# Two 16-head attentions: scores in row tiles, a pipeline by batch, two rotating flip banks

## The edit

The unit becomes a whole batch with 16 heads, and the loop is unrolled. The mask is now periodic in 32 rows with four heads in each row tile, so four matmuls of depth 32 make the scores of a batch in four row tiles and four banks. v is kept with each head's 8 columns at their own place in a 32 wide tile (STEP = 40, so that slices at multiples of 32 place head j at columns 8j), and four heads are summed up in place, which makes the output transposed already; a second set of such matmuls with ones makes the row sums in the same layout. In stage 4 GpSimd subtracts the peak. ScalarE normalises x and copies q, k and v out of PSUM. The bias of v is folded once into the output bias (bo + Wo bv). All that is transposed or projected passes through banks FLIP and FLIP + 1 in turn, and the sum of a batch into x comes in the step of its output product.

```diff
-LANE = P // 4
+LANES = 4
+LANE = P // LANES
+STEP = LANE + DH
 def narrow_constants():
-    return (np.arange(D)[:, None] // DH == np.arange(H)[None, :]).astype(np.float32)
+    row = np.arange(P)[:, None] % LANE // DH
+    return (row == np.arange(LANES)[None, :]).astype(np.float32)
...
+        def flip_bank(*user):
+            return FLIP + place[user] % 2
...
             @block.gpsimd
...
+                def own_of(b):
+                    pool.wait_ge(drained, place["k", b // G] + 1)
+                    if b >= 2:
+                        pool.wait_ge(scored, b - 1)
+                    nc.gpsimd.tensor_tensor(own[:, b % 2, :, :],
+                                            kT[:, b % G, :].unsqueeze(1).to_broadcast([P, LANES, keys]),
+                                            t["lane_of"][:, :].unsqueeze(2).to_broadcast([P, LANES, keys]),
                                             ALU.mult).then_inc(own_ready, 1)
+                def lower(b):
+                    for u in range(2):
+                        pool.wait_ge(peak_ready, 2 * b + u + 1)
+                        part = p[:, b % 2, HU * u:HU * (u + 1), :]
+                        nc.gpsimd.tensor_tensor(
+                            part, part, peak[:, b % 2, HU * u:HU * (u + 1)].unsqueeze(2).to_broadcast([P, HU, keys]),
+                            ALU.subtract).then_inc(lowered, 1)
...
+                for b in range(BATCH):
+                    if b + 1 < BATCH:
+                        own_of(b + 1)
+                    if not cross:
+                        lower(b)
+                    g = b // G + 1
+                    if g < GROUPS and b % G == 0:
+                        rstd_of(g)
+                    if g < GROUPS and b % G == 2 and cross:
+                        bias_x(g)
             @block.scalar
...
+                for step in range(BATCH + 1):
+                    b, g = step - 1, step // G + 1
+                    if b >= 0:
+                        exp_of(b, 0)
+                    if step % G == 3 and g < GROUPS:
+                        keep_k(g)
+                    if b >= 0:
+                        keep_pT(b, 0)
+                    if step % G == 3 and g < GROUPS:
+                        keep_q(g)
+                    if b >= 0:
+                        exp_of(b, 1)
+                    if step % G == 1 and step < BATCH:
+                        keep_v(step // G)
+                    if b >= 0:
+                        keep_pT(b, 1)
+                    if step % G == 1 and g < GROUPS:
+                        xn_of(g)
+                    if step % G == 2 and g < GROUPS:
+                        keep_xnT(g)
             @block.vector
...
+                def head_outputs(b):
+                    dve.wait_ge(weighed, b + 1)
+                    nc.vector.reciprocal(inverse[:, :], bank[:, SUMS, B:B + T]).then_inc(inverse_ready, 1)
...
+                    nc.vector.tensor_tensor(oT[:, b % 2, :], bank[:, SUMS, A:A + T], inverse[:, :],
                                             ALU.mult).then_inc(o_ready, 1)
...
+                for step in range(BATCH + 3):
+                    g = step // G + 1
+                    if step < BATCH:
+                        soften(step)
+                    if step >= 3:
+                        add_to_x(step - 3)
+                    if 2 <= step < BATCH + 2:
+                        head_outputs(step - 2)
+                    if step % G == 0 and g < GROUPS:
+                        moments_of(g)
             @block.tensor
...
+                def scores_of(b):
+                    pe.wait_ge(drained, place["q", b // G] + 1)
+                    pe.wait_ge(own_ready, b + 1)
+                    if b:
+                        pe.wait_ge(scores_read, 2 * b)
+                    for r in range(LANES):
+                        rows = slice(LANE * r, LANE * (r + 1))
+                        last = nc.tensor.matmul(bank[:, SCORE + r, 0:LANES * keys],
+                                                qT[rows, b % G * T:(b % G + 1) * T],
+                                                own[rows, b % 2, :, :].rearrange("p j m -> p (j m)"), start=True,
+                                                stop=True, tile_position=(LANE * r, 0))
+                    last.then_inc(scored, 1)
...
+                def weigh(b):
...
+                    for at_column, of_lane in ((A, lambda r, j: v[0:keys, b % G, r, LANE * j:LANE * (j + 1)]),
+                                               (B, lambda r, j: ones[0:keys, LANE * j:LANE * (j + 1)])):
+                        for j in range(LANES):
+                            for r in range(LANES):
+                                last = nc.tensor.matmul(
+                                    bank[LANE * r:LANE * (r + 1), SUMS, at_column:at_column + T], of_lane(r, j),
+                                    pT[0:keys, b % 2, LANES * r + j, :], start=(j == 0), stop=(j == LANES - 1),
+                                    tile_position=(0, LANE * r))
+                    last.then_inc(weighed, 1)
...
+                for step in range(BATCH + 3):
+                    g = step // G + 1
+                    if step < BATCH:
+                        scores_of(step)
+                    if step % G == 3 and g < GROUPS:
+                        project_k(g)
+                    if 1 <= step <= BATCH:
+                        flip_p(step - 1, 0)
+                    if step >= 3:
+                        output_of(step - 3)
+                    if step % G == 3 and g < GROUPS:
+                        project_q(g)
+                    if 2 <= step < BATCH + 2:
+                        weigh(step - 2)
+                    if step % G == 1 and step < BATCH:
+                        project_v(step // G)
+                    if 1 <= step <= BATCH:
+                        flip_p(step - 1, 1)
+                    if step % G == 2 and g < GROUPS:
+                        flip_xn(g)
```

More of the change, by code:

```diff
@@ L748, in narrow_attention @@
+        xn = sbuf(s + "_xn", [P, G, D])
+        xnT = sbuf(s + "_xnT", [P, GT])
+        source = sbuf(s + "_ctxT", [P, GM]) if cross else xnT
         qT = sbuf(s + "_qT", [P, GT])
         kT = sbuf(s + "_kT", [P, G, keys])
[L750 to L754, removed]
-        oT = sbuf(s + "_oT", [P, 2, T])
@@ L767, in narrow_attention @@
[L767 to L775, removed]
+        own = sbuf(s + "_own", [P, 2, LANES, keys])
@@ new lines, in narrow_attention @@
+        p = sbuf(s + "_p", [P, 2, H, keys])
+        peak = sbuf(s + "_peak", [P, 2, H])
+        pT = sbuf(s + "_pT", [P, 2, H, T])
+        v = sbuf(s + "_v", [P, G, LANES, LANES * STEP])
+        ones = sbuf(s + "_ones", [P, LANES * STEP])
+        inverse = sbuf(s + "_inverse", [P, T])
+        oT = sbuf(s + "_oT", [P, 2, T])
+        bq_scaled = sbuf(s + "_bq_scaled", [P, 1])
+        bv_wide = sbuf(s + "_bv_spread", [P, D])
+        bo = sbuf(s + "_bo_folded", [P, D])
+        sem = core.plain_semaphore
@@ new lines, in narrow_attention @@
+        bo_ready = sem(s + "_bo_ready")
+        xn_ready = sem(s + "_xn_ready")
+        ctx_landed = sem(s + "_ctx_landed")
+        own_ready = sem(s + "_own_ready")
+        filled = sem(s + "_filled")
+        drained = sem(s + "_drained")
+        scored = sem(s + "_scored")
+        biased = sem(s + "_biased")
+        peak_ready = sem(s + "_peak_ready")
+        lowered = sem(s + "_lowered")
+        exp_ready = sem(s + "_exp_ready")
+        weighed = sem(s + "_weighed")
+        inverse_ready = sem(s + "_inverse_ready")
@@ L776, in narrow_attention, with take @@
+        o_ready = sem(s + "_o_ready")
+        out_done = sem(s + "_out_done")
+        x_biased = sem(s + "_x_biased")
+        x_ready = sem(s + "_x_ready")
         core.start_stage(w.landed[s], w.count[s])
         bank = core.bank
-        Q, K, V = SCORE, SCORE + 1, SCORE + 2
-        WEIGHED, TAIL = WORK, WORK + 1
-        OT, OUT = 0, D
+        SUMS, OUT = WORK, WORK + 1
+        A, B = 0, T
+        scores_read = lowered if cross else biased
+        place = {}
+        def take(*user):
+            place[user] = len(place)
@@ new lines, in narrow_attention @@
+        for user in ("xn", "k", "q"):
+            take(user, 0)
+        for step in range(BATCH + 1):
+            g = step // G + 1
+            if step % G == 3 and g < GROUPS:
+                take("k", g)
+            for part in range(2):
+                if step:
+                    take("p", step - 1, 2 * part)
+                    take("p", step - 1, 2 * part + 1)
+                if part == 0 and step % G == 3 and g < GROUPS:
+                    take("q", g)
+                if part == 0 and step % G == 1 and step < BATCH:
+                    take("v", step // G)
+            if step % G == 2 and g < GROUPS:
+                take("xn", g)
@@ L788, in _ @@
                 def _(sp):
-                    with sp.Fori(0, GROUPS) as i:
-                        sp.wait_ge(v_done, at(i, 1, 0))
```

(57 more changed lines are left out.)

355 lines of the change are left out of this document (180 added, 175 removed).

## What the kernel has to compute

```python
def _L0_xattn_ref(x1, x2, Wq, bq, Wk, bk, Wv, bv, Wo, bo):     # stage 2
    q = x1 @ Wq.T + bq
    k = x2 @ Wk.T + bk
    v = x2 @ Wv.T + bv
    ...
    scores = jnp.einsum('bhnd,bhmd->bhnm', q, k) * scale
    attn = jax.nn.softmax(scores, axis=-1)
    o = jnp.einsum('bhnm,bhmd->bhnd', attn, v)
    o = o.transpose(0, 2, 1, 3).reshape(b, n, DIM)
    return o @ Wo.T + bo

def _L1_attn_ref(x, Wqkv, Wout, Wpos, coeffs):                 # stage 4
    ...
    logits = jnp.einsum('bihd,bjhd->bhij', q, k) * scale + pos_bias[None]
    attn = jax.nn.softmax(logits, axis=-1)
    out = jnp.einsum('bhij,bjhd->bihd', attn, v).reshape(B, S, D)
    return jnp.einsum('bsd,ed->bse', out, Wout)

x = x + _L0_attn_ref(_layernorm(x), ...)
x = x + _L0_xattn_ref(_layernorm(x), ctx_1024, ...)
x = x + _L0_ffn_ref(_layernorm(x), ...)
x = x + _L1_attn_ref(_layernorm(x), ...)
x = x + _L1_xattn_ref(_layernorm(x), ctx_1024, ...)
x = x + _L1_ffn_ref(_layernorm(x), ...)
```

## Baseline

| what | us |
|---|---|
| median of 2 runs | 2149.91 |
| the profiled execution's own time | 2149.33 |
| its span in the profile | 2147.1 |
| PE, PEld, DVE busy | 1751.5, 1178.5, 1256.1 |
| ACT, POOL busy | 758.9, 558.4 |
| first to last score matmul (L962) | 456.5 to 1363.8, with stage 3 in between |

### One profiled run, no edit

The page is one execution under the profiler, slowest core; times in us unless marked ns, Lnnn a source line. Parts: engine busy times, 40 slices in busy tenths (PEclk is TensorE's granted clock), DMA queues, the critical chain, the costliest instruction groups (busy, mean ns, idle before and its releaser), DMA issues. The chain is left out here.

```text
span 2147.1 us, 32025 instructions
## 1 busy us (share of the span) xinstructions
PE 1751.5 (82%) x10645; PEld 1178.5 (55%) x10645; DVE 1256.1 (59%) x3003; ACT 758.9 (35%) x1335; POOL 558.4 (26%) x486
## 2 busy tenths in 40 slices
PE   4899998959999799994777877688889988947980
PEld 2555555546666477772444444456666666634570
DVE  2565666546666465653888788765555666565331
ACT  1222222235555333331444444344444444411240
POOL 1343444334343011102343344110000000034205
PEclk9999999989999899997999999899999999957995
DMA  3500000000000000000000000000000000002213
GB/s 99 169 5 5 5 5 5 6 6 6 6 6 0 1 0 0 0 0 20 1 0 0 0 0 0 4 1 3 3 3 3 3 3 3 1 1 80 78 45 93
DMA packets 55216, 35.85 MB, mean 17 GB/s; under 512 B 14004, under 2 KB 50686, under 8 KB 55038
## 3 DMA queue, kind: packets, MB, share of 16 engines
q1 hardware_dynamic: 53118, 31.01, 5.2%
q0 software_dynamic: 2048, 4.20, 0.7%
HBM read 23.64 MB, written 11.55 MB: 16 GB/s over the span
## 5 line engine op out<-in xcount | busy, mean ns | idle before, releaser
L799 POOL TENSOR_TENSOR s_own<-s_kT,w_s_head_of 128x616 f32<-128x616 f32 (+1 forms) x128 | 208.8, 1644 | 274.2 <-DVE s_kT L872 116.6
L700 PE MATMUL bank<-ident,s_p 128*77 128x128 f32 (+1 forms) x1536 | 208.7, 280 | 69.1 <-ACT s_p L677 37.2
L709 ACT COPY s_pT<-bank 77x512 f32<-77x512 f32 (+1 forms) x384 | 205.4, 584 | 140.7 <-PE bank L700 140.6
L700 PEld LDWEIGHTS bank<-ident,s_p 128*77 128x77 f32 (+1 forms) x1536 | 174.6, 147 | 131.7 <-issue 62.3
L962 PE MATMUL bank<-s_own,s_qT 128*128 128x308 f32 (+1 forms) x512 | 207.1, 529 | 23.4 <-POOL s_own L799 21.3
L677 ACT ACTIVATE s_p<-s_p 128x616 f32<-128x616 f32 (+1 forms) x192 | 159.7, 832 | 139.3 <-DVE s_p L667 121.3
L135 POOL TENSOR_TENSOR s_ln_variance<-s_ln_moments,ln_eps 128x4 f32<-128x4 f32 x56 | 11.2, 200 | 725.4 <-DVE s_ln_moments L129 725.4
L1609 PEld LDWEIGHTS bank<-s_v,s_pT 77*128 77x128 f32 x1024 | 123.7, 192 | 34.4 <-issue 18.1
L654 DVE TENSOR_REDUCE s_peak<-bank 128x8 f32<-128x616 f32 x128 | 101.6, 794 | 61.2 <-PE bank L962 53.2
L1130 ACT ACTIVATE s_hT<-bank,w_s_b 128x512 f32<-128x512 f32 x128 | 87.9, 687 | 139.6 <-PE bank L1243 138.1
L1582 PE MATMUL bank<-s_vo,s_ctxT 128*77 128x512 f32 x256 | 132.1, 597 | 5.4 <-ACT s_v L1487 5.4
(11 more groups left out here) (234 smaller groups left out, 3131.8 us busy)
## 6 DMA issues: line engine op xcount, KB each, us to landing
sorted_tokens<-s_rows SPq DMA_DIRECT2D x1, 3072.0 KB, 12.9
routed_tokens<-s_xnT SPq DMA_DIRECT2D x12, 256.0 KB, 2.3
s_ctxT<-ctxT SPq DMA_DIRECT2D x16, 154.0 KB, 2.2
w_s_gateup<-s_gateup SPq DMA_DIRECT2D x1, 2048.0 KB
out<-x_all SPq DMA_DIRECT2D x8, 256.0 KB, 2.6
lam_scratch<-s_soft SPq DMA_DIRECT2D x8, 128.0 KB, 1.7
s_lam<-lam_scratch SPq DMA_DIRECT2D x64, 16.0 KB, 1.7
w_s_w1T<-s_w1T SPq DMA_DIRECT2D x1, 1024.0 KB
```

The lines of the kernel that those rows point to most:

```text
L700: last = nc.tensor.transpose(self.core.bank[0:self.keys, FLIP + q % 2, j * T:(j + 1) * T], self.p[:, u % 2, 4 * (q % 2) + j, :], self.core ...
L709: self.nc.scalar.copy(self.pT[0:self.keys, u % 2, h:h + 4, :].rearrange("m h t -> m (h t)"), self.core.bank[0:self.keys, FLIP + q % 2, :]) ...
L799: nc.gpsimd.tensor_tensor(own[:, u % 2, :, :], kT[:, u // 2, :].unsqueeze(1).to_broadcast([P, HU, keys]), t["head_of"][:, h:h + HU].unsque ...
```

## Timing with the edit

Change in run time: -6.9%.

The changed kernel takes 2000.74 us (median of 2 runs, 2000.06 to 2001.41) against 2149.91 us before: a ratio of 0.9306, 95% interval 0.9266 to 0.9346, 149 us less. The profiled execution spans 1999.6 us against 2147.1 us.

What follows compares the result with a forecast made beforehand. VectorE was taken to set the second attention's step, TensorE's work the first's. 2150 - 132 (second attention) - 28 (first attention) = 1990 us, taken as 1995 us; range 1955 to 2055 us, faster by over 2% at 0.92.

Steps and rivals of the forecast that it cites:

- 132 us off stage 4: Second 16-head attention: 32 steps of 6.8 us and 12 us of filling and emptying make 230 us, from 362 us.
- 28 us off stage 2: First 16-head attention: 5.5 us a batch with waits, 176 us and 8 us of edges make 184 us, from 212 us.
- Row tiles: Second attention's scores: four row tiles in four banks stream together, about 1 us a batch instead of 2 x 1.88 us.
- VectorE sets the step, 6.8 us: Second attention: VectorE keeps 4.9 us and some 1.5 us of small work, 6.4 us; with some waiting 6.8 us.
- TensorE, put at 5.5 us: Second attention, a batch: scores about 1 us, weighing 1.8 to 2.6 us, flips behind it gone; TensorE ends near 5.5 us.
- The subtraction on GpSimd: Second attention: GpSimd subtracts twice a batch, about 2 us each; with one mask product 5.1 us.
- TensorE's 6.0 us a batch: First attention: TensorE's time before; less score time and flips, plus more weighing, gives about 5.0 us, 5.5 us with waits.
- row tiles in series: Milder adverse form: only the score row tiles run one after another; about 2055 us.
- The worst case: Row tiles in series, weighing matmuls at 0.1 us each, GpSimd's subtraction at 3 us: steps 11.5 and 7.5 us, 2185 us.

## Looking back

### Why the prediction was right, and where its steps were not

The forecast was 1995 us, in 1955 to 2055 us, by 132 us off stage 4 (the self attention with bias) and 28 us off stage 2 (the cross attention). Measured were 2000.74 us, and in the trace 120 and 28 us. The direction and the size were right. Several steps towards them were not.

**The main cause of the measured outcome is the new order: whole batches in a pipeline of several steps, in which the next group is prepared beside the batches instead of between them.** To it belong a mask product of a quarter of the size, the small work off VectorE, and projections made ahead. The forecast did not price it on its own. With the scores over 128 rows again and the subtraction back on VectorE, so with both large pieces of engine work undone, the kernel still ran at 0.9545 of the time before: 98 of the 149 us remained. There stage 4 had VectorE busy 270 of 296 us, against 303 of 379 us before: 33 us less work and 50 us less idle time. The traces place this gain. In stage 4 the last group, which prepares no next one, took 8.1 us a batch before and 8.0 us there; the other groups took 11.7 us and 8.7 us. In the kernel before, VectorE made no pass over scores for 7.4 us at such a boundary. With the k and q projections of the changed kernel moved back to the start of each group, it took 32 us more. How the rest divides between the smaller mask products, the copies and the normalisation moved to ScalarE and the fewer handovers was not measured; that stays open. As other parts did not add up, the 32 us need not be a plain share of the 98 us.

**Row tiles: the overlap was right, its place in the sum was too large.** The prediction took the scores of a batch from 3.76 to about 1 us; they take 1.14 us. It made this and the moved subtraction the substance of the gain in stage 4. With 128-row scores put back the kernel took 48 us more than the changed one, about a third of the gain.

**"VectorE sets the step, 6.8 us" failed.** This was the step of stage 4, VectorE's 6.4 us of work and some waiting. The sum of VectorE's work was about right (201 us busy in 32 steps is 6.3 us). But four batches take 30.8 us, 7.7 us a batch, and taking 0.65 us a batch off VectorE (a copy in place of the reciprocal) left that unchanged. The waiting, put at 0.4 us a batch, was 1.4 us. TensorE, put at 5.5 us, was the busier engine: 213 us between the first scores and the last sum, 6.7 us a batch. Flips, scores, weighing and output product take 5.7 us, about as forecast; projections and flips of the normalised x, 4 us a group, add 1 us a batch that the term lacked. In a plain step of 5.97 us a round of TensorE and ScalarE can be followed, flips, copies, exponential, flips, copies, weighing, and VectorE and GpSimd deliver the next subtraction at about the same moment; taking 12 of 16 matmuls with ones away, and so time off TensorE, gave 22 us. The other three steps of four carry projections and normalisation, and TensorE and ScalarE wait on each other: in one of them ScalarE's 1.65 us of normalisation stands before the exponential, TensorE idles 2.1 us, and the clock falls for about 4 us.

**The subtraction on GpSimd** takes 1.90 us, for about 2 forecast. Its worth depends on the rest: 26 us with row tiles, 4 us with 128-row scores, and 59 us lost when made alone on the kernel before.

**The lengths of the stages were misread, twice in the same direction.** Stage 2 was taken as 212 us, 6.6 us a batch. Its window ended too early, in the seventh of eight groups: the stage was 265.6 us, 7.8 us a batch in its middle, and TensorE's 6.0 us a batch were 7.0 us. Stage 4 was 385.9, not 362 us, as filling and emptying lay outside its window. The forecast lengths after, 184 and 230 us, were short by 54 and 36 us for the same reason and because the steps were priced too near to the busiest engine's work (5.5 and 6.8 us for 6.8 and 7.7 us). In the differences, 28 and 132 us, those errors largely cancelled. That the total came out within 6 us was therefore in part luck.

**The adverse cases.** The forecast had row tiles in series at about 2055 us. A program with the same columns in series over 128 rows took 0.9528, about 2048 us, so the columns were priced well. Over 32 rows in series it took 0.9852, about 2118 us: the fall of the clock was not thought of. The worst case, steps of 11.5 and 7.5 us, was added up to 2185 us without the 20 us of filling and emptying that the forecast itself counts; with them it is about 2205 us.

### What to carry to other kernels

Before pricing a change engine by engine, measure what the engines' idle time is made of: here a restructured order was worth twice the overlap of the row tiles, and both single pieces, laid on the old order, made the kernel slower. Where work comes in groups, compare the steps of a group that prepares a next one with those of the last, which does not: the difference is what the preparation costs. After an estimate from busy time, follow one full step through the timeline across two engines; if a round of handovers is as long as the busiest engine, the engine is not the bound. Check a window against the first and last instruction of the stage before dividing by it.

### What the runs showed of the hardware that was not expected

- With matmuls over 32 rows the granted clock fell. Run one after another in place of 128-row matmuls of the same columns, they brought stage 4 from 0.97 to 0.83 with TensorE busy 333 of 347 us; in one place TensorE fell from 2.4 to 1.2 GHz after some 3 us of them without an idle gap. That was worth 70 us of a whole kernel. Two at a time on the kernel before, the clock of stage 4 went from 0.96 to 0.74 and a smaller amount of work, with the same scores as before, made the kernel 29 us slower. Four at a time in the changed kernel it was 0.92.
- Four row tiles of 512 columns took 1.14 us together and 3.69 us in series at full clock, 3.2 times. The Trainium skill, "TensorE: Matmul & The Clock Gate", section "Measured speedup vs the span model", states 3.07 times for four tiles of 32 rows and 512 columns; the trace agrees closely.
- A reciprocal of 128x128 elements out of PSUM took 0.95 us on VectorE where a copy of them took 0.29 us and a reciprocal of 128x16 took 0.25 us.
- VectorE's normalisation of four 128x128 tiles took 1.11 us alone and 4.31 us beside GpSimd's operations on SBUF, while bias and peak passes kept their 1.21 us. The Trainium skill, "SBUF — State Buffer", section "Who interferes with whom", says that GpSimd and a VectorE operation in a mode with two ports take a shared pair of ports in turn, each for a whole instruction. The trace agrees with that: the first two of the four tiles took 1.94 and 1.93 us and each ended with a GpSimd operation of 1.90 us, and the other two, with GpSimd idle, took 0.34 us each.
